# Layer-norm statistics in a fused eight-core kernel: the broadcast matmuls are issued after the next coupling cycle

### What is the reference?

```python
def _layernorm(x, axis=-1, eps=1e-5):
    m = jnp.mean(x, axis=axis, keepdims=True)
    v = jnp.var(x, axis=axis, keepdims=True)
    return (x - m) / jnp.sqrt(v + eps)
...
gf = _global_net(x.mean(axis=1, keepdims=True), ...)
out = x
for _ in range(3):
    h = _gelu(out @ w1 + b1)      # 1024 -> 1024
    h = _gelu(h @ w2 + b2)        # 1024 -> 512
    h = _gelu(h @ w3 + b3)        # 512 -> 256
    tf = sigmoid(h @ w4 + b4)     # 256 -> 1
    coupling = 0.1 + adaptive_range * ((0.7 * gf + 0.3 * tf) - 0.5) * 2.0
    out = out + coupling * _twist(out)
...
x = x + 0.5 * _L0_ffn_ref(_layernorm(x), ...)
x = x + _L0_attn_ref(_layernorm(x), ...)
x = x + 0.5 * _L0_ffn_ref(_layernorm(x), ...)
```

### What does the change do?

`emit_ln_stats` is cut in two. The last part, in which TensorE spreads the two rows (waiting for VectorE's last row operation), becomes `emit_stats_rep`. In the loop over pairs of blocks it is emitted one coupling cycle later. The two layer norms before the loop keep their order. No instruction is added or removed.

```diff
@@ emit_ln_stats
                         s_ve.v += 1
-                        rows_done = s_ve.v
+                        st8[(b, "rows")] = s_ve.v
+
+                    def emit_stats_rep(b):
+                        rows_done = st8[(b, "rows")]
 
                         @blk.tensor
                         def _(te, rd=rows_done):
@@ emit_ln
                         emit_ln_stats(b)
+                        emit_stats_rep(b)
                         emit_ln_affine(b)
@@ loop over pairs of blocks
                         if b + 2 < NBLK:
                             emit_ln_stats(b + 2)
                         emit_cycle(b, 1)
+                        if b + 2 < NBLK:
+                            emit_stats_rep(b + 2)
                         emit_cycle(b + 1, 1)
                         emit_cast(b)
                         emit_cast(b + 1)
...
                             emit_ln_affine(b + 2)
                             emit_ln_stats(b + 3)
                         emit_cycle(b + 1, 2)
+                        if b + 3 < NBLK:
+                            emit_stats_rep(b + 3)
                         emit_res(b + 1)
                         if b + 3 < NBLK:
                             emit_ln_affine(b + 3)
```

### What did one profiled run look like?

The page is one execution under the profiler, slowest core; times in us unless marked ns, Lnnn a source line. Parts: engine busy times, 40 slices in busy tenths (PEclk is TensorE's granted clock), DMA queues, the critical chain, the costliest instruction groups (busy, mean ns, idle before and its releaser), DMA issues. The chain is left out here.

```text
span 5223.1 us, 34729 instructions; the slowest of 8 cores (5179.9 to 5223.1 us)
## 1 busy us (share of the span) xinstructions
PE 2715.9 (52%) x10855; PEld 1130.2 (22%) x10855; DVE 1704.9 (33%) x2399; ACT 1255.6 (24%) x1457; POOL 222.2 (4%) x203
## 2 busy tenths in 40 slices
PE   1111055564656736666665765843226466456474
PEld 0000022221212312222222322320002222122222
DVE  3222233324243222322331431425532332433333
ACT  1111132332323323023113113101113223132231
POOL 0000000000000011111012002100000000000000
PEclk8555578777878878888888889876558687677686
DMA  3333400100000031231232132141130010010000
GB/s 107 131 131 129 138 0 17 49 1 32 33 16 17 17 101 33 73 83 39 65 81 49 34 102 53 29 123 64 48 101 0 16 49 1 16 49 12 21 1 32
DMA packets 358786, 272.80 MB, mean 52 GB/s; under 512 B 271541, under 2 KB 273617, under 8 KB 358610
## 3 DMA queue, kind: packets, MB, share of 16 engines
q1 hardware_dynamic: 358610, 270.59, 17.2%
HBM read 192.96 MB, written 77.59 MB: 52 GB/s over the span
## 5 line engine op out<-in xcount | busy, mean ns | idle before, releaser
L206 PE MATMUL p1pH<-p1xnp,p1cw 128*128 128x512 bf16 x1536 | 405.2, 432 | 142.8 <-ACT p1h L97 129.7
L206 PE MATMUL p4pH<-p4xnp,p4cw 128*128 128x512 bf16 x1536 | 410.7, 436 | 101.3 <-ACT p4h L97 80.7
L206 PE MATMUL ptr<-idf,x0t 128*128 128x128 f32 x256 | 58.1, 396 | 434.1 <-DMA x0t<-hs 335.5
L206 PEld LDWEIGHTS p1pH<-p1xnp,p1cw 128*128 128x128 bf16 x1536 | 164.2, 109 | 387.9 <-issue 254.5
L206 PEld LDWEIGHTS p4pH<-p4xnp,p4cw 128*128 128x128 bf16 x1536 | 165.5, 109 | 351.0 <-issue 220.2
L97 DVE TENSOR_SCALAR p4crow<-row,c 1x512 bf16<-1x512 f32 x24 | 12.8, 533 | 667.3 <-ACT row L97 667.3
L97 DVE TENSOR_SCALAR p1crow<-row,c 1x512 bf16<-1x512 f32 x24 | 12.8, 533 | 645.4 <-ACT row L97 645.4
L206 PE MATMUL pA_<-xn_p,wq_strip 128*128 128x512 bf16 x512 | 134.9, 414 | 168.5 <-DVE xn_p L97 107.3
L206 PE MATMUL p1pG<-p1h,p1cw 128*128 128x512 bf16 (+1 forms) x816 | 183.8, 379 | 57.5 <-ACT p1h L97 57.5
L206 PE MATMUL p4pG<-p4h,p4cw 128*128 128x512 bf16 (+1 forms) x816 | 183.8, 379 | 57.4 <-ACT p4h L97 57.4
L97 ACT ACTIVATE row<-row 1x512 f32<-1x512 f32 x80 | 50.1, 627 | 663.4 <-DVE row L97 661.1
(11 more groups left out here) (218 smaller groups left out, 4453.0 us busy)
## 6 DMA issues: line engine op xcount, KB each, us to landing
x_sb<-x2f SPq DMA_DIRECT2D x12, 2048.0 KB, 8.9
x0t<-hs SPq DMA_DIRECT2D x8, 2048.0 KB, 8.2
x0f<-stg SPq DMA_DIRECT2D x8, 2048.0 KB, 7.7
x_sb<-x1f SPq DMA_DIRECT2D x8, 2048.0 KB, 9.4
wq_strip<-awq SPq DMA_DIRECT2D x64, 256.0 KB, 3.3
wk_strip<-awk SPq DMA_DIRECT2D x64, 256.0 KB, 3.0
wq_strip<-awm SPq DMA_DIRECT2D x64, 256.0 KB, 3.2
wo_strip<-awo SPq DMA_DIRECT2D x64, 256.0 KB, 3.3
```

Of the source, the lines that this page charges most:

```text
L206: i = getattr(e, name)(*a, **kw)
```

### How fast was the old version?

| | |
|---|---|
| time, two runs | 5227.95 and 5333.36 us, median 5280.65 |
| profiled execution: its own time / span | 5224.72 / 5223.1 us |
| spans of the eight cores | 5179.9 to 5223.1 us |
| TensorE matmul busy | 2715.9 us, 52% |
| VectorE / ScalarE busy | 1704.9 us, 33% / 1255.6 us, 24% |
| mean granted TensorE clock | 0.764 to 0.769 of full speed |

### What did the forecast say?

The prediction took the passes around the change to be bound by handovers, not by any engine's busy time. From 5228 us, a gain of 104 less 18 less 12, or 74 us, gave 5155 us, range 5110 to 5215 us.

### Faster or slower?

Change in run time: -1.2%.

| | before | after |
|---|---|---|
| median of all runs | 5234.84 us (10 runs) | 5162.51 us (13 runs) |
| lowest run | 5218.56 us | 5154.94 us |
| ratio to before | 1 | 0.9876, 95% interval 0.9861 to 0.9892 |
| span of the profiled execution, slowest core | 5223.1 us | 5160.9 us |
| TensorE matmul busy | 2715.9 us | 2703.2 us |

A forecast was written before the change was run, and what follows sets the result against it.

The forecast's parts named there:

- ScalarE ends the chain after the change, 8.7 us earlier: At 12 layer norms, ScalarE's row operations and table reload let the first GELU start at about 1405.4 against 1414.15: 104 us.
- The matmuls cost 2 to 3.75 us behind a middle cycle and nothing behind a pair's last one: Spreading matmuls delay the ready next cycle at 6 middle places, 18 us in all; at 6 last places ScalarE waits anyway.
- The pause after two groups costs 0 to 2 us of clock, 1 us on average: TensorE fills both PSUM buffers, waits 3 to 4 us and may restart at a lower clock: 12 us over 12 places.
- The strongest way to the other side: After TensorE's new pause the rest of the cycle runs at the lower clock, losing up to 16 us; time near 5300 us.
- A part turning into waits for VectorE's twist: In the loops, part of the gain may become waits for VectorE's twist instead of reaching the end; no size given.

### Why was the prediction right?

The forecast was 5155 us (range 5110 to 5215), 1.4% faster; the median is 5162.51 us and the ratio 0.9876.

**The main cause.** Before, TensorE stood still for about 6.5 us in each layer norm while VectorE and ScalarE turned its sums into two rows, although the next cycle's matmuls needed none of them; it then spread the rows, 3.75 us, and only then began the cycle. The change lets TensorE begin that cycle at once, so that the first GELU runs 8.0 to 8.7 us earlier at the twelve places where the order changed (8.3 on average), as soon as ScalarE is through with its own row work. TensorE's waits for the rows fell from 98.6 to 20.8 us. That the stop, and not the moved matmuls, carries most of it was shown by a kernel with the matmuls moved and the stop kept: ratio 0.9952 (0.9926 to 0.9978), 25 us of the 65; by its trace 23 of 61.

**ScalarE ends the chain after the change, 8.7 us earlier: right, and a little too large as a mean.** The forecast took the end of the row operations plus one table load, and 6.7 us after the sums is what the trace shows at every place, against 14.7 to 15.4 before. It read the 8.7 us from the one place where the lead is largest. The gross gain over the twelve places is 99.5 us, where 12 x 8.7 made 104.

**The matmuls cost 2 to 3.75 us behind a middle cycle and nothing behind a pair's last one: right.** The start times of each cycle's coupling row, compared between the two traces, show 3.3 us given back at each of three places in the first FFN pass and 2.4 us at three in the second, 17 us against 18 forecast; behind the last cycle nothing came back. With only the last places changed the kernel ran at 0.9926, and they alone won 40 us. With the middle matmuls one cycle later still, where TensorE waits for ScalarE's casts, the 3.3 and 2.4 us vanished from the trace; the timed runs are too few to confirm that size.

**The pause after two groups costs 0 to 2 us of clock, 1 us on average: this is the term that was mis-sized.** TensorE now fills both PSUM buffers and then stands still until the first GELU frees one. From that GELU to the coupling row, with which the cycle's chain on TensorE ends, the changed kernel takes 1.5 to 2.6 us longer than the kernel before, 1.9 on average, where the forecast had 1. Over the twelve places that is 23 us, not 12. After the pause of 4.06 us the granted clock was 0.56 for 3.4 us, near the lower of the two levels, and 9 matmuls took the time of 16. With 16 matmuls that nothing reads in the pause the clock stayed at 1.00, the loss behind the first GELU was gone, and the kernel reached 0.9814 (0.9785 to 0.9842). With the measured terms the sum is 99.5 - 23 - 17 = 60 us, against 62 between the spans and 65 from the runs; with the forecast ones it was 74. Both errors went the same way, so the forecast gain is too large by 9 to 12 us; they did not cancel.

**The strongest way to the other side**, the lower clock for the whole rest of the cycle, did not happen: at the place read, the granted clock was 0.97 in the stretch that began 3.4 us after the restart. The forecast also left out that the cycle had started slowly before: the granted clock was 0.50 behind the stop, and the first group of 8 matmuls took 3.7 us (1409.19 to 1412.87) against 1.8 us in the changed kernel (16 in 3.63). That slow start lay ahead of the first GELU and was part of the 15.4 us; the change moved it behind the first GELU, where it costs about the same.

**A part turning into waits for VectorE's twist** was named as possible and did not appear: the rows after a pair's last cycle keep their whole lead.

What stays open: with the pause filled, the places of the second FFN pass gain 8.9 and 9.1 us, more than the 8.2 us by which their first GELU is earlier on average. Half of the surplus, 0.4 us, arises behind the first GELU: the filled kernel needs 25.2 to 25.4 us from there to the coupling row, the kernel before 25.2 to 26.0. The other 0.4 us arises ahead of the sums, in a stretch whose length differs between the two kernels by -1.5 to +1.3 us from place to place in both passes; no run isolated why.

### What carries over to other kernels?

On an engine that takes its instructions in order, issue work that waits for a long detour through other engines behind the next independent work, and count the gain up to the engine that ends last afterwards, not as the length of the wait that vanishes. Then look at where the moved work lands: in front of work that is ready it costs its full length, in front of a wait it costs nothing. If the new order leaves TensorE a pause of some microseconds, take the slower restart into the sum; here it was 1.5 to 2.6 us each time.

### What did the runs show of the hardware that was not expected?

- The pause alone did not show a lower clock: the granted clock read 1.00 in the 4.1 us in which TensorE did nothing and 0.56 in the 3.4 us after it, while it was busy again. The price of that pause stands in the stretch behind it. In the longer stop of the kernel before, 6.8 us, the reading fell inside the stop: 1.00 in its first 3.3 us, 0.69 in the rest, and 0.50 behind it.
- A shorter gap was harmless: with 0.61 us left of the pause, the following 48 matmuls took 10.52 us, 219 ns each.
- The float32 spreading, four pieces of 1x512, took 3.75 us behind the stop, at a granted clock of 0.50, and 2.96 and 2.77 us behind a running cycle, at 0.61 and 0.65, so moving it made it cheaper too.
- A table switch cost ScalarE 1.3 us in all: the row operations ended at 1382.97, the load ran from 1383.00 to 1384.28 and the GELU started at 1384.29. The Trainium skill (ScalarE: Activation LUTs, section "What ACT_TABLE_LOAD costs") gives 1283 ns for the load, with which the trace agrees, and a further 1380 ns of drain for every switch, which this row does not show; here the measurement decides.
